# Eight tiles instead of four in each batch of the convolution's input, beside the first layer's second group of expert blocks

## The edit

A batch has eight tiles, so there are two batches instead of four. The step number within a batch now runs from 0 to 7: step 0 takes the statistics of eight tiles, step 1 begins the Newton steps, steps 2 to 5 make two tiles each, and steps 6 and 7 do nothing for the batch. The first batch's statistics come beside block 16 instead of 12, and the last rows beside block 29 instead of 27.

```diff
-            BATCH_TILES = 4
+            BATCH_TILES = 8
             assert LOAD_TIME + BATCH_TILES + TG <= NB
 
             def first_conv_input(i):
...
                     if step == 0:
                         statistics(0, cols)
                     if step == 1:
                         newton_start(0, sl)
-                    if step >= 2:
+                    if 2 <= step < 2 + BATCH_TILES // 2:
                         if step == 2:
                             link(newton_end(0, sl))
```

## The computation

```python
def ffn(x):                                   # 8 experts, the best 2 of each token
    gate = softmax(x @ Wg + bg)
    expert_out = relu(x @ W1[e] + b1[e]) @ W2[e] + b2[e]      # 128 -> 512 -> 128
    scores, idx = top_k(gate, 2)
    return sum(expert_out[idx] * softmax(scores))

def attn(x):                                  # per channel, causal, length 256
    kernel = einsum('dn,dnk->dk', C * B_bar, powers)
    return irfft(rfft(x) * rfft(kernel))[:256] + D * x

x = x + 0.5 * ffn(layernorm(x))
x = x + attn(layernorm(x))
x = x + 0.5 * ffn(layernorm(x))
```

## The kernel as it stood

| what | value |
| --- | --- |
| median of 3 runs | 574.07 us (569.19 to 576.48) |
| profiled execution: its time, its span | 571.18 us, 569.4 us |
| busy TensorE, VectorE, ScalarE, GpSimd | 363.6, 365.0, 262.9, 315.5 us |
| first split of block 8 to the last split of the stage | 205.49 to 277.73 us |
| mean granted TensorE clock over the span | 0.863 |

### One profiled run, no edit

One profiled execution on the slowest core, in us unless ns is written; L12 is line 12 of the kernel. 1 busy time (PEld: TensorE's weight loads), 2 busy tenths in 40 slices (PEclk: granted clock), 3 DMA queues, 4 the chain that ended last, 5 costly groups with the idle time before them and its releaser, 6 DMA issues.

```text
span 569.4 us, 17565 instructions
## 1 busy us (share of the span) xinstructions
PE 363.6 (64%) x5970; PEld 338.1 (59%) x5970; DVE 365.0 (64%) x1191; ACT 262.9 (46%) x711; POOL 315.5 (55%) x362
## 2 busy tenths in 40 slices
PE   1410331986669787677888797420996667997960
PEld 1410330985658677576687597420985656997950
DVE  8799886776657458996289776771433223477526
ACT  2400560896676455345721540510664334775640
POOL 3004787577777488434400002777577777788750
PEclk9999999999898899889955555555899999999995
DMA  8996112232222799777172040112233223344347
GB/s 245 398 420 282 52 43 74 74 85 75 82 76 80 213 350 335 208 189 243 47 242 54 5 146 18 47 53 75 77 85 77 80 76 90 108 138 128 96 134 212
DMA packets 73860, 78.48 MB, mean 138 GB/s; under 512 B 9689, under 2 KB 64625, under 8 KB 73265
## 3 DMA queue, kind: packets, MB, share of 16 engines
q1 hardware_dynamic: 62530, 54.40, 31.2%
q0 software_dynamic: 10624, 22.89, 12.4%
q10 hardware_dynamic: 624, 0.08, 0.1%
HBM read 46.06 MB, written 31.28 MB: 136 GB/s over the span
## 4 chain that ended last, share of the span: by engine, by line
issue 32%; POOL 24%; DMA 15%; DVE 13%; PE 12%; ACT 3%; SPq 0%; POOLq 0%; DVEq 0%; ACTq 0%
POOL slot_x L447 14%; PE bank L1021 10%; POOL pair_y L458 9%; DMA pair_y<-ysb,rowid 7%; DMA yg<-pair_y 4%; DMA slot_x<-xrow,slots 3%; DVE xa L882 2%; DVE xm L666 1%; DVE hsplit L852 1%; PE bank L1072 1%; DVE xm L926 1%; POOL yg L288 1%; ACT hsplit L558 1%; DVE rowid L859 1%; DMA xs<-slot_x 1%
## 5 line engine op out<-in xcount | busy, mean ns | idle before, releaser
L458 POOL DMA_INDIRECT pair_y<-ysb,rowid x156 | 153.2, 982 | 85.2 <-ACT ysb L564 45.5
L1021 PE MATMUL bank<-w2p,hsplit 128*128 x1872 | 134.7, 224 | 54.7 <-DVE hsplit L852 54.5
L852 DVE SCALAR_TENSOR_TENSOR hsplit<-bank,hsplit 128x512 f16<-128x512 f32 x156 | 107.2, 688 | 72.1 <-ACT hsplit L558 70.7
L1021 PEld LDWEIGHTS bank<-w2p,hsplit 128*128 128x128 f16 x1872 | 112.7, 100 | 65.0 <-DVE hsplit L852 63.9
L447 POOL DMA_INDIRECT slot_x<-xrow,slots x128 | 129.4, 1011 | 39.1 <-issue 32.3
L1021 PE MATMUL bank<-xt,w1p 128*128 128x128 f16 x1872 | 137.7, 226 | 3.7 <-issue 1.6
L1021 PEld LDWEIGHTS bank<-xt,w1p 128*128 x1872 | 116.2, 102 | 6.8 <-issue 3.4
L558 ACT ACTIVATE hsplit<-bank 128x512 f16<-128x512 f32 x156 | 94.7, 607 | 37.6 <-PE bank L1021 37.1
L564 ACT ACTIVATE ysb<-bank 128x128 f32<-128x128 f32 x156 | 44.5, 285 | 89.6 <-PE bank L1021 43.5
L552 ACT ACTIVATE xt<-bank 127x256 f16<-127x256 f16 x156 | 60.1, 388 | 36.8 <-PE bank L1072 36.7
L508 ACT ACTIVATE hsplit<-xa,nmr,rstd 128x128 f32<-128x128 f32 x80 | 37.6, 495 | 70.8 <-DVE nmr L655 58.2
(11 more groups left out here) (149 smaller groups left out, 376.9 us busy)
## 6 DMA issues: line engine op xcount, KB each, us to landing
toep<-kern_d SPq DMA_DIRECT2D x16, 896.0 KB
slot_x<-toep SPq DMA_DIRECT2D x4, 2515.5 KB, 17.1
xs<-slot_x SPq DMA_DIRECT2D x156, 64.5 KB
toep<-in_L_ffn_W_dram SPq DMA_DIRECT2D x2, 2048.0 KB, 13.3
yg<-pair_y POOLq DMA_DIRECT2D x32, 128.0 KB, 3.6
yg<-pair_y SPq DMA_DIRECT2D x32, 128.0 KB, 2.8
toep<-kern_d SPq DMA_DIRECT2D x2, 2048.0 KB, 8.1
pair_y<-ysb,rowid POOLq DMA_INDIRECT x156
```

The costliest lines, as they stand in the source:

```text
L458: pool.indirect_dma_start(out=pair_y[layer][g], out_offset=bass.IndirectOffsetOnAxis(ap=row, axis=0), in_=ysb[:, n % YS_RING, :], in_offse ...
L852: V.scalar_tensor_tensor(hl[:, n % HRING, :], HB[n % HRING][:, :], 0.0, hh[:, n % HRING, :], ALU.max, ALU.subtract).then_inc(s_hl, 1)
L1021: return nc.tensor.matmul(o, lhsT=a, rhs=b, start=start, stop=stop)
```

## Forecast, written ahead of the run

The prediction took VectorE to bound the stage where the change acts. Its terms, 4.8 - 2.9 + 1.9 = 3.8 us less, gave 570.0 us, between 566.0 and 574.5 us.

## Measured

Faster: a run takes 1.1% less time than it did.

The changed kernel takes 567.24 us (median of 20 runs, 563.47 to 570.18), the kernel before 573.63 us in the runs beside it. The ratio is 0.9894, with a 95% interval of 0.9868 to 0.9919: 6.1 us less. Ratios and their intervals leave out the few runs that lie over 1.5% above the fastest of their kernel, and differences of whole times in us are taken from the ratios, not from the medians. The profiled execution has a span of 562.2 us, against 569.4 us.

A forecast was written before the change was run, and what follows sets the result against it.

The forecast's parts named there:

- a balance that had the wrong sign: New place of the side work: 2.9 us lost in blocks 12 to 15 against 1.9 us gained by its later end.
- VectorE sets the pace of this stage: Where the change acts, VectorE is the limit, busy 31.12 of 33.70 us from 228.60 to 262.30 us.
- Two chains fewer are worth 4.8 us: Two of four Newton chains on VectorE go, 2.4 us each, paid per instruction and hardly by columns: 4.8 us less.
- Statistics keep their number of tiles: Statistics, normalisation and splits on VectorE were to keep their number of tiles; no gain was counted for them.
- Blocks 12 to 15 give 2.9 us back: Blocks 12 to 15, now light, take 2.18 us each against 1.45 us of VectorE work: 0.73 us lost each, 2.9 us.
- The later end of the side work gains 1.9 us: Side work ends at block 29, not 27; two more blocks pass at 0.67 us instead of 1.6 us: 1.9 us gained.
- the pace of the engines' loop: Ten blocks behind the side work pass in 16.20 us, about 1.6 us each, paced by TensorE, ScalarE and VectorE.
- The strongest way to a slower kernel: Bunched matrix loads, late rows: blocks 12 to 15 at 2.7 us, tail's nine at 2.3 us; costs 2 + 6 us, about 578 us.
- The shift reaches the end whole: The reversal and convolution wait for this stage's last block, so the whole 3.8 us gain was to reach the end.

## Looking back

### Why the prediction was right in its direction, and where a step failed

The prediction put the gain at 3.8 us; 6.1 us were measured. The main cause of the measured outcome is two Newton chains fewer on VectorE, in a stage that VectorE bounds: with the four chains put back at the new places, the kernel went from 0.9894 of the time before to 0.9961, 3.8 us of the 6.1. The rest, 2.2 us (0.1 to 4.4), is the new place of the side work. The measured 567.24 us lies inside the stated range, 566.0 to 574.5 us, but the width of the range covered a balance that had the wrong sign: the new place was to cost 1.0 us.

The profiles give the stage's gain, 7.29 us from block 8 to block 38, in three parts: ahead of block 30 VectorE has 5.06 us less work (50.61 to 45.55 us) and stands idle 1.53 us more (6.84 to 8.37 us), and the tail from block 30 to 38 is 3.76 us shorter. The forecast for the three was 4.8, -2.9 and 1.9 us.

- **VectorE sets the pace of this stage: right.** From block 16 to 30 it was busy 33.12 of 35.75 us before and 34.39 of 36.93 us after, and work put back there lengthened the stretch by about as much: with the four chains back, 4.8 us by the forecast, it took 42.08 us, 5.15 us more.
- **Two chains fewer are worth 4.8 us: right in kind, near in size.** They are worth 3.8 us by the ratios (with intervals that leave about 2.6 us either way) and 5.15 us in that stretch of the profile. A chain is paid by the instruction: its first nine instructions took 1.62 us with 4 columns and 1.65 us with 8. The Trainium skill, "VectorE: DVE Perf Modes", section "The TRN2 errata — SBUF-src ops pay a fixed extra latency per instruction", says that VectorE's and ScalarE's operations on operands in on-chip memory (SBUF) carry a fixed extra cost for each instruction, which weighs more the smaller the operand; by that rule and by this trace, doubling the width of a tiny operation is almost free.
- **"Statistics keep their number of tiles", so no term for them: a small miss.** The instructions are the same in number, but from the first of them to the next split a batch of four took 1.32 us (215.65 to 216.97 us) and one of eight 2.36 us (224.69 to 227.05 us). Two joins of batches save 2 x (2 x 1.32 - 2.36) = 0.56 us.
- **Blocks 12 to 15 give 2.9 us back: right for the blocks, too large as a loss.** They were forecast at 2.18 us each and took 8.29 / 4 = 2.07 us, and VectorE stood idle in them for 2.82 us. But it had stood idle 1.18 us between the same blocks before, which the sum put at nothing, so the loss is 1.6 us.
- **The later end of the side work gains 1.9 us, so that the new place costs 1.0 us on balance: this step failed.** The place is worth a gain. With only the start moved by two blocks, and all four chains kept, the kernel took 571.48 us against 574.76 us (ratio 0.9946, interval 0.9910 to 0.9983), 3.1 us less, where the same arithmetic gives about 0.4 us. The mis-sized term is the tail: from block 30 to 38 it took 14.79 us before and 11.03 us after, 3.76 us less, not 1.9.
- **What the term left out: waits for rows.** The prediction read 1.6 us a block behind the side work as the pace of the engines' loop. That average mixes blocks that pass at 0.66 us, at which VectorE splits without a wait, the loop's pace of 1.51 us, and waits: the steps to the splits of blocks 32 and 34 took 2.21 and 3.33 us, 2.5 us above the pace together. In the longer one TensorE stood 1.20 us for the rows of block 35, which had been asked for 0.52 us behind the last 896 KB load of the convolution matrix.
- **What shows it.** With the last three matrix loads issued behind the rows, the stage of the kernel before was 2.2 us shorter, and in none of the four kernels with these loads out of the way did TensorE wait for rows in the tail. Between those kernels the later end shortens the tail by 1.74 us (the change, 12.38 to 10.64) and 1.64 us (the start moved by two blocks, 12.26 to 10.62): that part of the term was near 1.9, and the other 2 us go with the waits for rows. With those loads put behind the output reads, moving the start by two blocks gained nothing (575.54 us without, 576.35 us with), and in the stage 0.14 us instead of 3.01 us. The reason is argued and not shown: with the side work ending two blocks later, the last loads are issued while VectorE is still the limit. The Trainium skill, "DMA: Bandwidth & Descriptors", section "Queues, rings and completion order", says that each DMA engine takes its descriptors in the order of the ring; rows and matrix loads are issued by one engine here, and the wait of the rows behind the load in this trace agrees.
- **The strongest way to a slower kernel didn't occur.** It had blocks 12 to 15 at 2.7 us and late rows in the tail; they took 2.07 us, and the late rows were in the kernel before.
- **The shift reaches the end whole: right for the change.** The first addition after the stage came 6.25 us earlier (285.44 to 279.19 us), and 6.1 us is what the runs gave. It is no rule: the 2.2 us that the stage of the kernel before gained from the loads behind the rows were lost again behind the stage (ratio 0.9995).

What stays open: how often the wait for rows falls in the tail. With the new places and four chains one execution still waited 1.04 us for the rows of block 35, so the later end does not exclude the wait; that it makes it rarer or shorter is not shown. Each kernel was profiled once.

### What to carry to other kernels

On an engine that bounds a stage, join chains of tiny linked instructions over more columns, as here over 8 instead of 4: count instructions, not elements. When side work is moved, read also what the stretch behind it waits for; an average per block there may hold a transfer's wait that the move removes. And a large load taken out of one stretch of a queue can be paid where it lands next: two such moves here made a stage 2.2 us shorter and the kernel no faster.

### What the runs showed of the hardware that was not expected

Rows that stand in a queue behind a large load can come late, and how far behind it they were asked for does not decide it alone. Rows asked for 0.52 us behind a load of 896 KB were used 6.39 us later, after TensorE had stood 1.20 us for them. Rows asked for 1.72 us behind it were used 4.28 us later with no wait in the changed kernel, and 5.51 us later after 1.04 us of waiting in the kernel with its places and four chains. The profiles do not show when the rows landed.

Three such loads, 2.7 MB, issued ahead of the output reads of the upper eight tiles went with waits of VectorE for these reads of 4.67 us and 4.03 us, where the kernel before had none.
